# A software-pipelined graph network: the loop over its rounds, or all 19 rounds written out

### What does this kernel compute?

```python
x = _layernorm(x + _L0_gnn_ref(x, adj, ...), axis=-1)   # hypergraph convolution, twice
x = _layernorm(x + _L1_gnn_ref(x, adj, adj, ..., 512), axis=-1)   # attention, 8 heads, scores times 2*adj
x = _layernorm(x + _L2_gnn_ref(x, adj, L2_gnn_W), axis=-1)   # mean over neighbours
x = _layernorm(x + _L3_gnn_ref(x, adj, ...), axis=-1)   # two hops with exp(leaky_relu) weights
```

### Which lines change?

Each engine's loop is gone: a Python loop writes all 19 rounds into the program, and an operation is left out where its graph does not exist. `Batch` holds a plain number, so all waits and addresses are constants. Each engine's order of operations, the waits and the tiles are as before.

```diff
--- before.py
+++ after.py
@@ -46,22 +46,20 @@
 class Batch:
 
 
-    def __init__(self, reg, offset):
-        self.reg, self.offset = reg, offset
+    def __init__(self, n):
+        self.n = n
 
     def at(self, per, n):
-        if self.reg is None:
-            return self.offset * per + n
-        return self.reg * per + (self.offset * per + n)
+        return self.n * per + n
 
     def index(self):
-        return self.offset if self.reg is None else (self.reg if not self.offset else self.reg + self.offset)
+        return self.n
 
     def first(self):
-        return self.reg is None and self.offset == 0
+        return self.n == 0
 
     def before(self):
-        return Batch(self.reg, self.offset - 1)
+        return Batch(self.n - 1)
 
 
 class Signal:
@@ -686,18 +684,11 @@
     def drive(eng, engine, stages):
         order = engine_order(engine)
 
-        def one(reg, first, last, offset):
+        for r in range(BATCH + LAG):
             for thread, op, n, before in order:
-                behind = THREADS[thread] + before
-                if first <= behind <= last:
-                    stages[thread + " " + op](Batch(reg, offset - behind), n)
-
-        for n in range(LAG + 1):
-            one(None, 0, n, n)
-        with eng.Fori(LAG + 1, BATCH) as r:
-            one(r, 0, LAG, 0)
-        for n in range(LAG):
-            one(None, n + 1, LAG, BATCH + n)
+                batch = r - THREADS[thread] - before
+                if 0 <= batch < BATCH:
+                    stages[thread + " " + op](Batch(batch), n)
 
     with nc.Block() as block:
         @block.sync
```

### What does the profiler show before the change?

One profiled execution on the slowest core, in us unless ns is written; L12 is line 12 of the kernel. 1 busy time (PEld: TensorE's weight loads), 2 busy tenths in 40 slices (PEclk: granted clock), 3 DMA queues, 4 the chain that ended last, 5 costly groups with the idle time before them and its releaser, 6 DMA issues.

```text
span 2288.6 us, 51110 instructions
## 1 busy us (share of the span) xinstructions
PE 1955.9 (85%) x15552; PEld 1716.6 (75%) x15552; DVE 1571.8 (69%) x4975; ACT 1301.6 (57%) x3084; POOL 669.4 (29%) x666
## 2 busy tenths in 40 slices
PE   3758899999898898989899898989989898997775
PEld 2647788888787887878788787878878787886664
DVE  4235578787677677767767766776776677687664
ACT  2225667675656556665655666565566656566632
POOL 0313133333142233324232332423333242332111
PEclk8679899999999899999989999998999999898987
DMA  4050616152342516233251513325161332515110
GB/s 129 0 167 16 197 30 193 48 168 74 106 108 93 150 33 176 65 110 104 93 149 45 172 57 110 104 93 149 45 176 53 110 104 93 149 51 144 46 45 11
DMA packets 213945, 226.91 MB, mean 99 GB/s; under 512 B 17392, under 2 KB 151408, under 8 KB 213616
## 3 DMA queue, kind: packets, MB, share of 16 engines
q1 hardware_dynamic: 213616, 222.89, 32.9%
HBM read 147.33 MB, written 75.50 MB: 97 GB/s over the span
## 4 chain that ended last, share of the span: by engine, by line
PE 57%; issue 16%; DVE 15%; ACT 4%; DMA 3%; POOL 1%; SPq 1%; DVEq 0%; ACTq 0%; POOLq 0%
PE bank L855 12%; PE bank L843 10%; PE bank L844 9%; PE bank L845 9%; PE bank L972 4%; PE bank L993 3%; PE bank L879 2%; DVE bn_b L1545 2%; PE bank L889 1%; DVE probs L1461 1%; PE bank L928 1%; PE bank L890 1%; PE bank L929 1%; DVE e_big L1586 1%; PE bank L938 1%
## 5 line engine op out<-in xcount | busy, mean ns | idle before, releaser
L1159 ACT ACTIVATE probs<-probs,neg_top 128x512 f32<-128x512 f32 x512 | 370.8, 724 | 149.4 <-DVE neg_top L1466 149.1
L1170 ACT ACTIVATE probs_t<-bank 128x512 f32<-128x512 f32 x512 | 305.4, 597 | 236.9 <-PE bank L855 236.2
L1461 DVE CUSTOM_DVE_ANT_0 probs<-bank,mask 128x512 f32<-128x512 f32 x512 | 351.1, 686 | 71.5 <-PE bank L972 56.3
L855 PE MATMUL bank<-ident,probs 128*128 128x128 f32 x2048 | 337.0, 290 | 22.8 <-ACT probs_t L1170 22.1
L855 PEld LDWEIGHTS bank<-ident,probs 128*128 128x128 f32 x2048 | 250.3, 148 | 70.8 <-issue 54.4
L972 PE MATMUL bank<-k_pack,q_pack 96*128 96x512 f32 x512 | 237.0, 468 | 30.2 <-DMA q_pack<-qk_kept 14.7
L843 PE MATMUL bank<-y_hi,adjt_hi 128*128 128x258 f32 x512 | 157.4, 307 | 34.9 <-issue 20.3
L993 PE MATMUL bank<-probs_t,values 128*32 128x128 f32 x4096 | 140.4, 278 | 29.4 <-ACT recip_t L1180 29.4
L844 PE MATMUL bank<-y_hi,adjt_lo 128*128 128x258 f32 x512 | 152.7, 298 | 0.0
L845 PE MATMUL bank<-y_lo,adjt_hi 128*128 128x256 f32 x512 | 151.9, 297 | 0.0
L1247 POOL TENSOR_TENSOR cx_lo<-cx_tmp,cx_hi 128x128 fp32r<-128x128 f32 x128 | 60.9, 476 | 296.8 <-ACT cx_hi L1189 267.4
(11 more groups left out here) (250 smaller groups left out, 6057.0 us busy)
## 6 DMA issues: line engine op xcount, KB each, us to landing
qk_kept<-qk_out SPq DMA_DIRECT2D x64, 512.0 KB, 3.0
adjt_whole<-adjt_kept SPq DMA_DIRECT2D x128, 256.0 KB, 4.0
k_pack<-qk_kept SPq DMA_DIRECT2D x48, 512.0 KB, 6.8
q_pack<-qk_kept SPq DMA_DIRECT2D x384, 64.0 KB, 2.8
adj_raw<-in_adj_dram SPq DMA_DIRECT2D x64, 256.0 KB, 4.6
adjt_kept<-adjt_raw SPq DMA_DIRECT2D x64, 256.0 KB, 2.4
mask<-in_adj_dram SPq DMA_DIRECT2D x64, 256.0 KB, 4.6
x_in<-in_x_dram SPq DMA_DIRECT2D x16, 512.0 KB, 5.6
```

The costliest lines, as they stand in the source:

```text
L855: last = pe.transpose(bank[:, c(s)], tiles[s], ident[:])
L1159: act.activation(probs[:, i % P_RING, :], probs[:, i % P_RING, :], ACT.Exp, bias=neg_top[:, i:i + 1], scale=SCALE2, accum_out=sums[:, i:i ...
L1170: act.activation(probs_t[:, i % PT_RING, :, :], ring_t.bank(f"t{i}")[:].rearrange("p (s q) -> p s q", s=NT), copy).then_inc(pt_ready.sem, 1)
L1461: dve.tensor_tensor_reduce(probs[:, i % P_RING, :], ring_s.bank(f"s{i}")[:], mask[:, row % M_RING, :], 1.0, -3.4e38, ALU.mult, ALU.max, to ...
```

### How long did it take before?

| what | value |
|---|---|
| time, median of 3 (lowest, highest) | 2294.06 us (2293.23, 2301.16) |
| profiled execution: time, span | 2290.36 us, 2288.6 us |
| busy: TensorE matmul, weight load | 1955.9 us (85%), 1716.6 us (75%) |
| busy: VectorE, ScalarE, GpSimd | 1571.8 us (69%), 1301.6 us (57%), 669.4 us (29%) |
| mean granted TensorE clock | 0.913 of full speed |
| two instruction queues | 161 packets, 2.64 MB and 168 packets, 1.38 MB |

### What happened to the run time?

Change in run time: -6.4%.

The kernel with all rounds written out takes 2146.56 us (median of four runs, 2141.63 to 2155.0), where the kernel before took 2293.64 us in the same comparison. The ratio is 0.9356, with a 95% interval of 0.9318 to 0.9393. The time lies inside the predicted range, 6 us under the predicted one.

The account below looks back on a forecast made before the run. TensorE and its hand-offs bound the kernel where changed. 462.0 us, twelve rounds in 1442 us and 240.5 us give 2145 us; 5.5 us more gives 2150, a little for the clock 2153 us, range 2130 to 2185 us.

Parts of the forecast that it names:

- wait for instructions: After each jump back: issue pauses of about 5.2 us a round on TensorE, 2.6 on VectorE, 1.5 on ScalarE.
- the one full round with constants: Round 3, mark to mark, 120.1 us: the twelve looped rounds fall from 1586.1 us to 1442 us at 120.2 us each.
- the parts ahead and behind: Up to round 4's mark 462.0 us stay; after round 16's mark the last 240.5 us of the span stay.
- 5.5 us between span and time: Whole kernel: added to the 2145 us span to give a measured time of 2150 us.
- Clock: Twelve rounds: TensorE, pausing less, may not hold a clock of 0.97; a little added, from 2150 to 2153 us.
- The difference is larger than the pauses: Looped stretch 133.5 us against 120.1 written out: 13.4 us, as engines' pauses at different times hold up the others.
- Instruction traffic: Two instruction queues: no new cost, since they already move 4.0 MB, as if every round were streamed anew.
- Register arithmetic: Ahead of each wait and address in the looped rounds: it goes with the jump back; no separate size given.
- The prediction's other side: Straight code longer than four rounds starves engines: 3.8 us more in each of twelve rounds, nothing saved, 2340 us; slower 0.02.

Follow-up runs that it names:

- the announced loop: Kernel before with its loop kept and `hint_back_edge=True` added to the loop call: 2162.96 us, ratio 0.9420.

### Why was the prediction right?

**Main cause.** The gain is the wait for instructions behind eleven jumps back. In the kernel before, one packet of instruction queue 8 begins in each of TensorE's eleven first pauses (2.9 to 3.8 us long), 0.4 to 1.3 us into it, and has landed before TensorE goes on; in each of VectorE's (2.5 to 2.8 us) it is one of queue 14, 0.6 to 0.9 us into it. For TensorE's pause from 608.47 to 611.82 us (queue, kind, packets, MB, share of 16 engines):

```profile
q8 instruction: 1, 0.02, 1.7%
```

In the announced loop no instruction packet begins in any of the eleven stops of 0.3 to 0.4 us that VectorE has left. With the loop kept and only the argument `hint_back_edge=True` added, the kernel took 2162.96 us; written out it took 2146.56 us, and with the plain loop about 2294 us. Nine tenths of the gain come without removing the loop or a single register instruction.

**The size came from a round that was already written out.** The prediction took the one full round with constants in the trace before, 120.1 us, for what all twelve would take, and reckoned with 120.2 us. In the profiled execution, the slowest of four, they took 120.7 us on average, 1448.6 us in all where 1442 us were forecast, and the parts ahead and behind kept their 462 and 240 us within 4 us. That step did not need to know the cause. The sum gave a span of 2145 us; the spans of the four executions are 2139.8 to 2153.2 us, with a median of 2144.8 us. The forecast lies 6 us over the measured time because it added 3 us for the clock and 5.5 us between span and time, of which only 1.8 us lie within one execution. So close a hit is partly luck, as the executions of this kernel differ by 13 us.

**Clock.** The prediction added 3 us in case TensorE could not hold a granted clock of 0.97 for twelve rounds. Rounds after the change show 0.96 to 0.97, and those of the loop 0.94; with the loop kept and its jump announced they show 0.96. The lower clock in the loop was an effect of the pauses: behind the first pause of 3.35 us the clock stood at 0.50 for some 6 us, and in the same place of the written-out kernel it is 1.00.

**The difference is larger than the pauses.** The prediction saw that 13.4 us between a written-out round and a looped one are more than the pauses of 5.2 us on TensorE, 2.6 us on VectorE and 1.5 us on ScalarE, and put the rest down to pauses that fall at different times and hold up the other engines. The pauses do fall at different times and add up: with the loop on TensorE alone the kernel took 2234.84 us, on all engines but TensorE 2210.7 us, and 85 + 62 us over the written-out kernel make the 148 us of the change. But that step left out TensorE's clock. The twelve rounds took 1586.1 - 1448.6 = 137.5 us more with the loop, 12.5 us a jump, 3.2 us more than the pauses of 9.3 us; 2.4 us of these are matmuls at half clock. TensorE's jump costs 7.7 us and not 5.3, since it runs at half clock behind the pause: 85 us over the eleven jumps of the kernel before.

VectorE's jump makes TensorE wait 2.4 us for a result that VectorE writes behind it. In the kernel before that place took some 2.9 us a jump more than in the written-out kernel, 32 us in all. With the loop on VectorE alone (2193.44 us) VectorE's jumps cost 48 us by the medians and 38 us by the same place in its trace, where the clock fell behind the wait in five rounds of eleven, once to 0.51 for 3.4 us; in the kernel before it fell there in one. So what an engine's jump costs alone is not exactly its share in the full loop. The jumps of ScalarE, GpSimd and SyncE are left with 62 - 48 = 14 us by the medians, 1.2 us a round; how much of it is ScalarE's pause of 1.5 us was not separated.

**Instruction traffic.** The prediction took the 4.0 MB in the two instruction queues for that of every round streamed anew, and so expected no new cost. There was none, but the reading was off: with every round written out the queues moved 2.90 MB.

**Register arithmetic** was named among what goes, without a price. It is small: with eleven rounds written out and every value still worked out from a register, at 1.7 times the number of such instructions, the kernel took 2175.12 us. In the announced loop some 2163 - 2147 = 16 us are left for registers, the jump itself and the pause of 0.3 us on VectorE at each; the four executions of the written-out kernel alone spread over 13 us, and how the 16 us divide stays open.

**Straight code did not starve.** The prediction's other side was a written-out program that pauses 3.8 us more in each round. TensorE's waits for issue at the linear products sum to 3.1 us over the whole execution, where they were 57.8 us, and those at the attention scores to 6.4 us, where they were 0.8 us. The pauses of 3.35 us on TensorE and 2.6 us on VectorE stand behind a jump; in the same places of straight code there is none.

### What carries over to other kernels?

When a kernel has a loop with peeled rounds, compare a full peeled round with a looped one in the same trace: the difference, 13.4 us a round here, estimates what the loop costs (12.5 us a jump here), before anything is built. Look for "issue" waits that occur once less often than the loop has trips (here eleven in twelve), and try announcing the back edge before unrolling; here that one argument gave 90% of the gain with the loop kept. Look at TensorE's granted clock behind a pause, whether its own or a wait for another engine: here it made 5.3 us of pauses cost 7.7 us, and a wait of 2.4 us cost some 4.2 us in the rounds in which the clock fell.

### What did the runs show that was not expected?

- A jump on TensorE paused it twice: 3.35 us, six matmuls, then 1.94 us. Announcing the jump left at most 0.3 us of the first and nothing of the second. Why there are two stays open.
- The pause of 3.35 us was followed by a granted clock of 0.50 over 6.3 us, in which TensorE ran 18 matmuls and paused once more; in the 6.9 us behind them it was 0.99. Why it falls to 0.50, and for that long, no run shows.
- The written-out program moved fewer instruction packets (127 and 100) than the loop (161 and 168). The first queue follows TensorE's loop alone: 161 packets with only TensorE looped, 127 with all others looped. With the jump announced it was 140 and 103. By bytes for each instruction executed, straight code moved 64 (2.90 MB for 45473, and 3.51 MB for 54846 with the registers kept), the plain loop 79 (4.02 MB for 51110) and the announced loop 61 (3.13 MB for 51170). The plain loop moved 15 bytes more for each than straight code; what they hold was not looked at.
- VectorE has 20.2 us of issue waits at the masked scores after the change, in 32 places, against 11.2 us before. In the announced loop they are 5.8 us. After the change most rounds have one of 0.85 us and one of 0.34 us, and so have the written-out rounds 2 and 3 of the kernel before. What they are stays open.
